# Per-sample Gram products of an embedding interaction: four samples in one matmul, or two matmuls of two samples in the 64-column halves of the array

## The chip, the core and the metric

The kernel runs on one core of a Trainium2 chip. That core has TensorE (PE in the rows; its weight loads are PEld), VectorE (DVE), ScalarE (ACT), GpSimd (POOL) and SyncE (SP), which run their own streams of instructions and wait for each other by semaphores. The metric is the time of one execution on the device in microseconds (us).

## The reference, cut to what matters

There are 512 samples. Each has one dense vector and 26 embedding vectors, all of 128 numbers; the products of all pairs of its 27 vectors, together with the dense vector (twice), go through three layers.

```
e = jnp.stack([tbl_0[ids[:, 0]], ..., tbl_25[ids[:, 25]]], axis=1)     # 512 x 26 x 128
combined = jnp.concatenate([dense_features[:, None, :], e], axis=1)     # 512 x 27 x 128
interactions = jnp.einsum('bfd,bgd->bfg', combined, combined)           # 27 x 27 for each sample
z = jnp.concatenate([dense_features, interactions[:, iu, ju]], axis=1)  # iu, ju: pairs f < g
h = jnp.concatenate([z, dense_features], axis=1)
h = jnp.maximum(h @ W_top1 + b_top1, 0.0)
h = jnp.maximum(h @ W_top2 + b_top2, 0.0)
y = h @ W_top3
```

## The kernel before, in words

The samples are worked through in four tiles of 128 (`TILES`). Vectors reach SBUF on two ways. Eight small tables are read whole at the start and the rows picked out by matmuls with one-hot matrices (`pick`, into the same PSUM banks that later hold the products); the vectors of the other 18 tables (21 in tile 0) are fetched by 75 gathers, which POOL issues one after the other (line 319), tile by tile. A gather may run at most 28 places (`RING`) ahead of the transposes.

For one tile the work goes like this:

- PE transposes the gathered vectors in six groups (`turn`, line 357); DVE copies the even groups into `vecT`, ACT the odd ones (line 511). A group is waited for until its gathers have landed.
- `products` (line 360): `vecT` holds, for each of 32 places, four samples side by side, 32 columns for each. One matmul takes four samples: their 123 columns are the weights, 4 x 26 columns are streamed, and the 27 x 26 blocks on the diagonal are the products that are wanted; the blocks off it mix two samples and aren't used. The data is fp32, and the trace shows each such matmul as two loads of weights and two matmul instructions. Eight matmuls fill one of two PSUM buffers (`gram[0]`, `gram[1]`, two banks each); this is one batch, and a tile has four. From the third on, a batch waits for the copies of the batch two before it.
- `pairs_copy` (line 500): DVE copies the blocks of samples s = 0 and 1 out of `gram` into `pairs`, ACT those of s = 2 and 3, four copies for each s, so eight per engine and batch, 32 per engine and tile (line 505).
- When all copies of a tile are done, ACT makes the rounded upper part `phi` of `pairs` (line 690), DVE the rest `plo` (line 517); PE runs the first layer on both (`layer1`, lines 393 to 417), ACT applies the ReLU, PE transposes, and the second layer follows (`layer2`, line 457).

The first layer of tile t holds the last transposes of tile t+1 between its matmuls (`IN_LAYER1`), and `products` of tile t+1 holds the transposes of tile t's hidden layer, after its second batch (line 379). Tile 3 has nothing behind it: after its products the copies, `phi`, the first layer in two halves of 256 columns and the second layer stand one behind the other. The order on each engine is that in which the code is written. In tile 0, where the picks still run, DVE makes the lower parts of the tables (`table_rest`) and of the first weights (`w1_rest`), ACT the upper ones (`upper`, `w1_upper`), and both have these between their batches of copies.

## Time and profile before

| what | value |
|---|---|
| three timed runs | 130.68, 131.59 and 131.63 us, median 131.59 us |
| profiled execution, its own time as the page gives it (the span) | 130.0 us |
| what the median has beyond that span | 1.6 us |
| busy share of the span | PE 82%, PEld 71%, ACT 66%, DVE 64%, POOL 63% |

The page counts no time for issuing DMAs as busy: POOL shows 63%, though it hands out gathers without a pause. Starts and durations are in us from the start of the span, means of a group in ns. In a row of a timeline or of a group, the bracket or the last field tells how long the engine sat idle before it and what ended that.

### The profile page before, as it was taken

What the parts mean: (1) busy time and instruction counts of PE and PEld (TensorE: products, weight loads), DVE (VectorE), ACT (ScalarE), POOL (GpSimd) and SP (SyncE); (2) the same over time, 40 slices, a digit from 0 to 9 for tenths busy, and PEclk for the clock granted to TensorE, in tenths of its full rate; (3) what the DMA queues carried; (4) which work ended last, traced back from release to release, by engine and by line L of the source; (5) the groups of instructions that cost most, each with busy time, mean ns of one, the idle gap of its engine ahead of it and who ended that gap; (6) DMA issues with size and microseconds to landing.
All of it is one profiled execution on the core that took longest, in us unless ns stands there. A gap on an engine that the chain in (4) does not pass through costs nothing.

```text
span 130.0 us, 2109 instructions
## 1 busy us (share of the span) xinstructions
PE 107.2 (82%) x654; PEld 92.8 (71%) x654; DVE 83.0 (64%) x232; ACT 85.6 (66%) x232; POOL 81.4 (63%) x82
## 2 busy tenths in 40 slices
PE   4909990079997988689999999999979767998992
PEld 4807870067885897588877998779968535997980
DVE  5099400779978989999872887646878310887201
ACT  5645900197897999999964799765999123776130
POOL 2888877778887877878877787877878750000000
PEclk9995999558999999999999999999999999999999
DMA  2799999726899899221122121212212120000000
GB/s 57 219 242 242 247 213 249 192 63 184 204 233 239 171 246 287 59 61 45 26 54 59 42 66 44 57 48 53 64 42 52 52 58 3 0 5 0 0 0 1
DMA packets 7584, 13.58 MB, mean 104 GB/s; under 512 B 2463, under 2 KB 3743, under 8 KB 7575
## 3 DMA queue, kind: packets, MB, share of 16 engines
q1 hardware_dynamic: 5175, 8.54, 26.9%
q0 software_dynamic: 2400, 4.92, 15.0%
q8 instruction: 5, 0.08, 0.3%
q14 instruction: 4, 0.03, 0.1%
HBM read 13.46 MB, written 0.00 MB: 104 GB/s over the span
## 4 chain that ended last, share of the span: by engine, by line
PE 26%; DMA 25%; ACT 15%; POOL 11%; DVE 10%; issue 8%; SPq 1%; POOLq 1%; DVEq 0%; ACTq 0%
DMA raw<-in_tbl 16%; POOL rows L319 11%; PE gram L374 10%; DMA idb<-in_ids_by_field 7%; ACT pairs L505 5%; DVE onehot L527 3%; PE turned L357 3%; PE h1p L409 3%; PE h1p L410 2%; ACT hi L637 2%; ACT wzhi L657 2%; DVE pairs L505 2%; DMA rows<-in_tbl,idx 2%; PE h1p L417 2%; DVE vecT L511 2%
## 5 line engine op out<-in xcount | busy, mean ns | idle before, releaser
L319 POOL DMA_INDIRECT rows<-in_tbl,idx x75 | 80.6, 1075 | 24.0 <-issue 22.0
L374 PE MATMUL gram<-vecT 128*123 128x104 f32 x256 | 29.4, 272 | 2.8 <-DVE pairs L505 0.8
L374 PEld LDWEIGHTS gram<-vecT 128*123 128x123 f32 x256 | 28.2, 187 | 4.5 <-issue 1.8
L505 DVE COPY pairs<-gram 27x48 f32<-27x48 f32 (+1 forms) x128 | 26.1, 204 | 7.9 <-PE gram L374 6.1
L505 ACT COPY pairs<-gram 27x48 f32<-27x48 f32 (+1 forms) x128 | 25.0, 195 | 6.3 <-PE gram L374 4.5
L337 PE MATMUL gram<-onehot,hi 125*128 125x512 f32 (+1 forms) x64 | 18.6, 441 | 12.1 <-ACT hi L637 10.3
L527 DVE TENSOR_SCALAR onehot<-idb,rowid 125x512 fp32r<-125x512 int32 (+1 forms) x53 | 20.6, 459 | 12.0 <-DMA idb<-in_ids_by_field 11.9
L337 PEld LDWEIGHTS gram<-onehot,hi 125*128 125x128 f32 x64 | 13.2, 220 | 15.0 <-issue 8.3
L637 ACT CAST hi<-raw 125x1024 fp32r<-125x1024 f32 x8 | 8.4, 1048 | 16.4 <-DMA raw<-in_tbl 16.4
L511 DVE COPY vecT<-turned 128x512 f32<-128x512 f32 (+2 forms) x12 | 11.5, 959 | 7.7 <-PE turned L357 7.6
L342 PE MATMUL gram<-onehot,lo 125*128 125x512 f32 (+1 forms) x64 | 14.9, 374 | 0.2 <-DVE lo L517 0.2
L511 ACT COPY vecT<-turned 128x256 f32<-128x256 f32 (+1 forms) x12 | 10.0, 836 | 7.5 <-PE turned L357 7.5
L357 PE MATMUL turned<-ident,rows 128*128 128x128 f32 x75 | 11.4, 276 | 2.7 <-DMA rows<-in_tbl,idx 2.5
L342 PEld LDWEIGHTS gram<-onehot,lo 125*128 125x128 f32 x64 | 12.0, 193 | 2.3 <-DVE lo L517 0.5
L357 PEld LDWEIGHTS turned<-ident,rows 128*128 128x128 f32 x75 | 8.8, 141 | 5.6 <-DMA rows<-in_tbl,idx 3.6
L517 DVE TENSOR_TENSOR lo<-raw,hi 125x1024 fp32r<-125x1024 f32 x8 | 9.8, 1221 | 3.0 <-ACT hi L637 3.0
L409 PE MATMUL h1p<-wzhi,phi 128*128 128x512 f32 (+3 forms) x28 | 10.4, 378 | 0.4 <-ACT phi L690 0.4
L410 PE MATMUL h1p<-wzlo,phi 128*128 128x512 f32 (+3 forms) x28 | 10.0, 364 | 0.0
L667 ACT COPY vecT<-whole 128x256 f32 (+5 forms) x18 | 8.5, 642 | 0.2 <-ACT whole L661 0.2
L417 PE MATMUL h1p<-wzhi,plo 128*128 128x512 f32 (+3 forms) x28 | 7.2, 372 | 0.0
L643 ACT ACTIVATE distance<-idb,minus_rowid 125x512 f32<-125x512 int32 (+1 forms) x11 | 7.1, 677 | 0.0
L409 PEld LDWEIGHTS h1p<-wzhi,phi 128*128 128x128 f32 (+1 forms) x28 | 5.3, 188 | 1.4 <-ACT phi L690 0.6
(73 smaller groups left out, 104.5 us busy)
## 6 DMA issues: line engine op xcount, KB each, us to landing
raw<-in_tbl SPq DMA_DIRECT2D x8, 480.0 KB
idb<-in_ids_by_field SPq DMA_DIRECT2D x8, 256.0 KB, 5.0
rows<-in_tbl,idx POOLq DMA_INDIRECT x75, 2.9
w1d<-in_W_top SPq DMA_DIRECT2D x2, 256.0 KB, 11.3
w2s<-in_W_top SPq DMA_DIRECT2D x1, 512.0 KB, 6.6
drows<-in_r_dense_features SPq DMA_DIRECT2D x1, 256.0 KB, 9.4
raw<-in_tbl SPq DMA_DIRECT2D x8, 20.0 KB
b2s<-in_b_top SPq DMA_DIRECT2D x1, 128.0 KB, 6.6
```

What stands on the lines that cost most here:

```text
L319: pool.indirect_dma_start(rows[:, place(t, v), :], None, tables[v - 1][:, :], bass.IndirectOffsetOnAxis(ap=idx[:, t, v - 1:v], axis=0)).th ...
L337: nc.tensor.matmul(picked_acc[k][:, b], hi[:, k, c, :], onehot[:, k, c, b], start=(c == 0), stop=False)
L342: last = nc.tensor.matmul(picked_acc[k][:, b], lo[:, k, c, :], onehot[:, k, c, b], start=False, stop=(c == LOTS - 1))
L357: last = nc.tensor.transpose(turned[g % 2][:, n, :], rows[:, place(t, v), :], ident[:, :])
L374: last = nc.tensor.matmul(gram[n % 2][0:FOUR, k, 0:QUADS * SLOTS], four.rearrange("p s v -> p (s v)")[:, 0:FOUR], four[:, :, 0:SLOTS], sta ...
L409: nc.tensor.matmul(acc, phi[0:k, c, :], wzhi[0:k, c, cols], start=False, stop=False)
L410: nc.tensor.matmul(acc, phi[0:k, c, :], wzlo[0:k, c, cols], start=False, stop=False)
L417: last = nc.tensor.matmul(acc, plo[0:k, c, :], wzhi[0:k, c, cols], start=False, stop=(c == ZC - 1))
L505: last = copy(pairs[jm * Q:jm * Q + NV, 0:slots, s * Q + n * BATCH_K:s * Q + (n + 1) * BATCH_K], gram[n % 2][s * Q:s * Q + NV, :, a:a + (s ...
L511: return copy(vecT[:, :, :, span(group)].rearrange("p k s v -> p v s k"), turned[g % 2][:, 0:len(group), :].rearrange("p v (s k) -> p v s ...
L527: nc.vector.tensor_scalar(onehot[:, k, c, b], idb[0:SHARE, k, b], rowid[0:SHARE, c:c + 1], None, AluOpType.is_equal).then_inc(marked_dve, 1)
L637: nc.scalar.copy(hi[:, k, :, :], raw[:, k, :, :]).then_inc(hi_ready, 1)
```

## The change

A product now takes two samples in place of four: 59 columns of weights, 2 x 26 columns streamed. Samples 0 and 1 of a place go into the PSUM partitions 0 to 63 and samples 2 and 3 into 64 to 127, which is one and the other 64-column half of the array. So each place has two matmuls of about half the width both ways, and of the 12 blocks off the diagonal 4 are left. A result takes 64 columns of PSUM rather than 128, so the same two banks hold sixteen places: a tile has two batches of sixteen, one for each buffer, no batch waits for copies inside a tile, and a copy moves 16 x 6 or 16 x 7 elements for each partition rather than 8 x 6 or 8 x 7. There are 16 copies per engine and tile.

```
--- before.py
+++ after.py
@@ -20,7 +20,9 @@
 ZHALF = (ZC + 1) // 2
 BIAS_ROW = Q * (SLOTS - QUADS * (ZC - 1))
 GRP = 4
-FOUR = Q * (QUADS - 1) + NV
+SIDE = 2
+GCOLS = Q * SIDE
+ROWS = Q * (SIDE - 1) + NV
 VPAD = Q
 SHARE = 125
 
@@ -29,7 +31,7 @@
 PICKED = PICKED_FIRST + PICKED_LATER
 NP, NF = len(PICKED), len(PICKED_FIRST)
 ACT_LOTS = [0, 2, 2, 2, 1, 1, 1, 2]
-BATCH_K = 8
+BATCH_K = 16
 GRAMS = TB // QUADS // BATCH_K
 WARM_UP = 21
 
@@ -169,20 +171,17 @@
 
         turned = [pb(f"turned{k}", [128, GRP, TB]) for k in range(2)]
 
-        gram = [pb(f"gram{k}", [128, BATCH_K, 128]) for k in range(2)]
-        picked_acc = [gram[k][:, 0:GRP, :].rearrange("p a b -> p (a b)") for k in range(2)]
+        gram = [pb(f"gram{k}", [128, BATCH_K, GCOLS]) for k in range(2)]
+        picked_acc = [gram[k][:, 0:BATCH // GCOLS, :].rearrange("p a b -> p (a b)") for k in range(2)]
         h1p = pb("h1p", [TB, N1])
         h1Tp = pb("h1Tp", [128, C1, TB])
         h2p = h1Tp[:, 0:N2 // TB, :].rearrange("p a b -> p (a b)")
 
 
 
-        def flat(bank):
-            return bank[:, 0:C1 // 2, :].rearrange("p a b -> p (a b)")
-
-        last_h1p = [h1p[:, 0:N1 // 2], flat(gram[0])]
-        last_h1Tp = [h1Tp[:, 0:C1 // 2, :], gram[1][:, 0:C1 // 2, :]]
-        last_h2p = flat(turned[0])
+        last_h1p = [h1p[:, 0:N1 // 2], picked_acc[0][:, 0:N1 // 2]]
+        last_h1Tp = [h1Tp[:, 0:C1 // 2, :], picked_acc[1][:, 0:N1 // 2].rearrange("p (a b) -> p a b", b=TB)]
+        last_h2p = turned[0][:, 0:N2 // TB, :].rearrange("p a b -> p (a b)")
 
         ids_in = sem("ids_in")
         idb_in = [sem(f"idb_in{k}") for k in range(2)]
@@ -365,17 +364,14 @@
                 for n in range(GRAMS):
                     if t == 0 and n < 2:
                         pe.wait_ge(kept, BEFORE - 1 + n)
-                    if n >= 2:
-
-                        pe.wait_ge(pairs_dve, t * GRAMS + n - 1)
-                        pe.wait_ge(pairs_act, t * GRAMS + n - 1)
                     for k in range(BATCH_K):
-                        four = vecT[:, n * BATCH_K + k, :, :]
-                        last = nc.tensor.matmul(gram[n % 2][0:FOUR, k, 0:QUADS * SLOTS],
-                                                four.rearrange("p s v -> p (s v)")[:, 0:FOUR],
-                                                four[:, :, 0:SLOTS], start=True, stop=True)
+                        for s in range(0, QUADS, SIDE):
+                            few = vecT[:, n * BATCH_K + k, s:s + SIDE, :]
+                            last = nc.tensor.matmul(gram[n % 2][s * Q:s * Q + ROWS, k, 0:SIDE * SLOTS],
+                                                    few.rearrange("p s v -> p (s v)")[:, 0:ROWS],
+                                                    few[:, :, 0:SLOTS], start=True, stop=True)
                     last.then_inc(gram_done, 1)
-                    if n == 1 and hidden_before:
+                    if n == 0 and hidden_before:
                         turn_hidden(t - 1)
 
             def layer1(t, turns=((), ()), acc=h1p[:, :], cols=slice(0, N1), last_hidden=False):
@@ -501,7 +497,7 @@
 
             for jm in range(QUADS):
                 slots = len(range(jm, SLOTS, QUADS))
-                a = s * SLOTS + jm
+                a = s % SIDE * SLOTS + jm
                 last = copy(pairs[jm * Q:jm * Q + NV, 0:slots, s * Q + n * BATCH_K:s * Q + (n + 1) * BATCH_K],
                             gram[n % 2][s * Q:s * Q + NV, :, a:a + (slots - 1) * QUADS + 1:QUADS]
                             .rearrange("p k c -> p c k"))
@@ -603,10 +599,8 @@
             mark(6)
             batch_copies(0, 0)
             table_rest(6)
+            w1_rest(0)
             batch_copies(0, 1)
-            w1_rest(0)
-            batch_copies(0, 2)
-            batch_copies(0, 3)
             mark(7)
             table_rest(7)
             w1_rest(1)
@@ -739,11 +733,9 @@
 
             act.wait_ge(ones_ready, 1)
             batch_copies(0, 0)
+            w1_upper(0)
+            w1_upper(1)
             batch_copies(0, 1)
-            w1_upper(0)
-            batch_copies(0, 2)
-            w1_upper(1)
-            batch_copies(0, 3)
             upper(7)
             pairs_upper(0)
             keep(6)
@@ -760,10 +752,8 @@
                 hidden(t)
                 dense_upper(t + 1)
                 batch_copies(t + 1, 0)
+                hidden_turned(t)
                 batch_copies(t + 1, 1)
-                hidden_turned(t)
-                batch_copies(t + 1, 2)
-                batch_copies(t + 1, 3)
                 pairs_upper(t + 1)
 
             t = TILES - 2
```

Two places in the order. On DVE in tile 0, rows of before, from the lower part of table 6 on (`pairs<-gram` are the copies, `lo` and `wzlo` the lower parts of a table and of the first weights, which both read two SBUF tensors):

```order
L517 TENSOR_TENSOR lo<-raw,hi 125x1024
L505 COPY pairs<-gram 27x7x8 x2
L505 COPY pairs<-gram 27x6x8 x2
L505 COPY pairs<-gram 27x7x8 x2
L505 COPY pairs<-gram 27x6x8 x2
L517 TENSOR_TENSOR wzlo<-w1z,wzhi 128x1024
L505 COPY pairs<-gram 27x7x8 x2
L505 COPY pairs<-gram 27x6x8 x2
L505 COPY pairs<-gram 27x7x8 x2
L505 COPY pairs<-gram 27x6x8 x2
```

And DVE in tile 0 of the changed program, from the same instruction on:

```order
L513 TENSOR_TENSOR lo<-raw,hi 125x1024
L513 TENSOR_TENSOR wzlo<-w1z,wzhi 128x1024
L501 COPY pairs<-gram 27x7x16 x2
L501 COPY pairs<-gram 27x6x16 x2
L501 COPY pairs<-gram 27x7x16 x2
L501 COPY pairs<-gram 27x6x16 x2
L523 TENSOR_SCALAR onehot<-idb,rowid 125x384 x6
```

The two subtractions, which had a batch of copies between them, now follow each other, and one batch of copies stands behind them where two did.

On PE around the products of tile 3, whose end nothing overlaps, rows of before (`turned` are the transposes, `h1Tp<-w2s,h1T` the second layer of tile 2; a program's fp32 matmul is one row entry here and two in the trace):

```order
L427 MATMUL h1Tp<-ident,h 128x128 x4
L357 MATMUL turned<-ident,rows 128x128 x2
L374 MATMUL gram<-vecT 123x104 x32
L457 MATMUL h1Tp<-w2s,h1T 128x256 x4
L393 MATMUL h1p<-wdhi,dhi 128x256
```

And the same place in the changed program:

```order
L423 MATMUL h1Tp<-ident,h 128x128 x4
L356 MATMUL turned<-ident,rows 128x128 x2
L370 MATMUL gram<-vecT 59x52 x64
L453 MATMUL h1Tp<-w2s,h1T 128x256 x4
L389 MATMUL h1p<-wdhi,dhi 128x256
```

The products become 64 matmuls of 59 by 52 in place of 32 of 123 by 104; what stands around them is the same.

## Rows read from the trace of the kernel before

**Rows 1.** The page: busy time of PE, and granted clock in 40 slices of 3.25 us.
```profile
PE 107.2 (82%) x654; PEld 92.8 (71%) x654; DVE 83.0 (64%) x232; ACT 85.6 (66%) x232; POOL 81.4 (63%) x82
...
PE   4909990079997988689999999999979767998992
...
PEclk9995999558999999999999999999999999999999
```

**Rows 2.** Timeline of POOL: start, duration, engine, line, operation, count, idle before.
```profile
53.27 1.34 POOL L319 DMA_INDIRECT rows<-in_tbl,idx  x1 [0.30 <-issue]
...
59.99 2.63 POOL L319 DMA_INDIRECT rows<-in_tbl,idx  x1 [0.31 <-issue]
...
105.30 0.95 POOL L319 DMA_INDIRECT rows<-in_tbl,idx  x1 [0.30 <-issue]
```

**Rows 3.** Waits of POOL: who waited for whom, us in total, times, longest.
```profile
POOL rows L319 <- issue: 22.0, 72, 0.3
```

**Rows 4.** Timeline of PE, 94 to 108.5 us: the transposes that waited for gathers.
```profile
95.71 0.66 PE L357 MATMUL turned<-ident,rows 128*128 128x128 f32 x4 [0.78 <-DMA rows<-in_tbl,idx]
...
102.86 0.44 PE L357 MATMUL turned<-ident,rows 128*128 128x128 f32 x2 [0.91 <-DMA rows<-in_tbl,idx]
...
105.31 0.44 PE L357 MATMUL turned<-ident,rows 128*128 128x128 f32 x2 [0.62 <-DMA rows<-in_tbl,idx]
...
107.81 0.44 PE L357 MATMUL turned<-ident,rows 128*128 128x128 f32 x2 [0.18 <-DMA rows<-in_tbl,idx]
```

**Rows 5.** The chain that ended last, from the last gather on: start, us, what.
```profile
105.30 2.46 DMA rows<-in_tbl,idx
...
108.97 1.95 PE gram L374 x16
...
112.72 3.73 PE gram L374 x32
116.48 0.20 DVE pairs L505
...
118.24 0.63 ACT phi L690
```

**Rows 6.** The same chain in tile 1: PE alone, with full clock.
```profile
74.05 3.42 PE gram L374 x32
77.48 0.87 PE turned L357 x8
78.35 1.73 PE h1Tp L457 x8
```

**Rows 7.** Groups of instructions by shape: count, busy us, mean ns, idle before.
```profile
L374 PEld LDWEIGHTS gram<-vecT 128*123 128x123 f32 x256 | 28.2, 187 | 4.5 <-issue 1.8 <-DVE pairs L505 1.8 <-DVE vecT L511 1.0
L505 DVE COPY pairs<-gram 27x56 f32<-27x56 f32 x64 | 13.2, 206 | 7.0 <-PE gram L374 6.1
L505 DVE COPY pairs<-gram 27x48 f32<-27x48 f32 x64 | 12.9, 201 | 0.9
L511 DVE COPY vecT<-turned 128x512 f32<-128x512 f32 x8 | 8.7, 1092 | 3.4 <-PE turned L357 3.3
L457 PEld LDWEIGHTS h1Tp<-w2s,h1T 128*128 128x128 f32 x24 | 4.3, 190 | 0.5
L517 DVE TENSOR_TENSOR plo<-pairs,phi 128x512 fp32r<-128x512 f32 x4 | 2.8, 690 | 2.1 <-ACT phi L690 2.1
L517 DVE TENSOR_TENSOR plo<-pairs,phi 128x384 fp32r<-128x384 f32 x4 | 2.3, 564 | 0.0
L511 DVE COPY vecT<-turned 128x256 f32<-128x256 f32 x3 | 1.9, 642 | 4.3 <-PE turned L357 4.3
```

**Rows 8.** Timeline of DVE, 48 to 66 us: subtractions that read two SBUF tensors.
```profile
52.57 1.23 DVE L517 TENSOR_TENSOR wzlo<-w1z,wzhi 128x1024 fp32r<-128x1024 f32 x1
...
59.45 1.22 DVE L517 TENSOR_TENSOR lo<-raw,hi 125x1024 fp32r<-125x1024 f32 x1
60.59 1.22 DVE L517 TENSOR_TENSOR wzlo<-w1z,wzhi 128x1024 fp32r<-128x1024 f32 x1
```

**Rows 9.** Timeline of PE in tile 0: the first products and the pick behind them.
```profile
45.83 3.66 PE L374 MATMUL gram<-vecT 128*123 128x104 f32 x32 [0.54 <-ACT vecT L511]
...
55.61 1.68 PE L337 MATMUL gram<-onehot,hi 125*128 125x384 f32 x8 [1.05 <-DVE pairs L505]
```

More of the change, by code:

```diff
@@ L22 @@
 GRP = 4
[L23 removed]
+SIDE = 2
+GCOLS = Q * SIDE
+ROWS = Q * (SIDE - 1) + NV
 VPAD = Q
@@ L170, in dlrm_tower @@
         turned = [pb(f"turned{k}", [128, GRP, TB]) for k in range(2)]
-        gram = [pb(f"gram{k}", [128, BATCH_K, 128]) for k in range(2)]
-        picked_acc = [gram[k][:, 0:GRP, :].rearrange("p a b -> p (a b)") for k in range(2)]
+        gram = [pb(f"gram{k}", [128, BATCH_K, GCOLS]) for k in range(2)]
+        picked_acc = [gram[k][:, 0:BATCH // GCOLS, :].rearrange("p a b -> p (a b)") for k in range(2)]
         h1p = pb("h1p", [TB, N1])
```

41 lines of the change are left out of this document (15 added, 26 removed).

## The prediction

> **What bounds the kernel now.** I read the page first: PE is busy for 82% of the span [rows 1], so a change of PE's products looks as if it must count. The next view says otherwise. In the timeline of POOL a gather takes 0.95 us and the next follows 0.30 us later [rows 2], and the waits of POOL show only this issue time, 22.0 us over 72 gathers, and next to nothing for other engines [rows 3]. So POOL hands out gathers at 1.25 us each without a pause from the start to 106.25 us, whatever PE does: that sets the time up to there. The timeline of PE before that point agrees: its last groups of transposes waited 0.78, 0.91, 0.62 and 0.18 us for gathers [rows 4], so PE has 0.78 + 0.91 + 0.62 + 0.18 = 2.49 us of room in tiles 1 and 2. The last view is the chain of waits from the last gather on: issued at 105.30, landed 2.46 us later, the products of tile 3 begin at 108.97, `phi` begins at 118.24 [rows 5], and the rest runs to 130.0. Of the products in the other tiles only what goes beyond the room counts; those of tile 3 stand in the open, 118.24 - 108.97 = 9.27 us from the first product to `phi`. The sum is about these 9.27 us.
>
> What they are made of: with full clock 32 product instructions take 3.42 us, 0.107 us each [rows 6]. The first batch, 16 instructions, takes 1.95 us [rows 5], so 0.24 us pass between the last one's turn and the end; copies start 0.03 us later. Batches three and four start when the copies of the first are done, 112.72, and end 3.73 us later, 116.45; the last eight copies run from 116.48 to 118.24, 0.22 us each [rows 5].
>
> **What an instruction of half the width costs.** No row has one. A load of 123 columns and two passes over 104 columns need 0.107 us. The transposes, with 128 columns of weights, take 0.87 / 8 = 0.109 us, and the second layer, whose 256 streamed columns make the stream the longer part, 1.73 / 8 = 0.216 us, 0.84 ns for each column [rows 6]. By that, 104 streamed columns need 0.088 us, less than 0.107: the load sets the pace of the products, at 0.107 / 123 = 0.87 ns a column. For 59 columns that gives 0.0513 us (the stream of 52 would need 0.044). Lower bound: the two halves of the array load and stream side by side, 0.0257 us. Upper bound: nothing falls with the columns, 0.107 us. Between them stands the slope of the loads' own durations, 187 ns for 123 columns and 190 for 128 [rows 7], 0.6 ns a column, which takes 38 ns off for 64 columns less: 0.069 us. I take 0.0513 us, since the stretch of 32 products is the row nearest to it, and call the price p. A tile then has 128 instructions in place of 64: 128 x 0.0513 = 6.57 us of PE against 64 x 0.107 = 6.85.
>
> **What a copy of twice the size costs.** DVE's two sizes, 48 and 56 elements, take 201 and 206 ns [rows 7], so 0.6 ns an element; 52 more give 31 ns. `plo` on the same engine goes from 564 to 690 ns for 128 elements, 1.0 ns each; the copy into `vecT`, also strided and out of PSUM, from 642 to 1092 ns for 256 elements, 1.76 ns each [rows 7]. Bounds for a mean of 104 elements: 235 and 295 ns. I take 1.0 ns, 256 ns, because over 8 elements a slope is poorly seen and `plo` is contiguous like the copy's output; with the 14 ns between copies (1.76 / 8 less 206), eight take 2.16 us, bounds 1.99 and 2.47. Per tile DVE falls from 32 x 0.22 = 7.0 us to 4.3, and ACT alike. In tiles 0 to 2 that is worth nothing by itself, for POOL's gathers cover it; without that cover it would be worth up to 2.7 us a tile.
>
> **The sum for tile 3.** No batch waits for copies now, the first batch's copies are done well before the second batch ends, and only the last eight stand open: 108.97 + 128 x p + 0.24 + 0.03 + 2.16 = 117.97, then `phi`, against 118.24: **0.26 us earlier**. The 0.23 us that batch three waited is gone, and so is 0.28 of PE, but the copies left at the end are 0.40 longer. As a rule for any p from 0.034 up: the shift is 128 x (p - 0.0534). The second layer of tile 2 and three matmuls of the first layer follow the products on PE as before and end before `phi`.
>
> **Tiles 0 to 2.** PE's products of tiles 1 and 2 keep their length. In tile 0 PE waits for copies today and the pick behind them starts at 55.61, after 1.05 us of waiting [rows 9]; that wait goes, the pick starts up to 2.9 us earlier, and POOL hides it. What isn't hidden: DVE's subtractions that read two SBUF tensors hold up the gather that starts under them. At 59.99 one took 2.63 us rather than 0.95 while `lo` and `wzlo` ran from 59.45 to 61.81; at 53.27 one took 1.34 under the `wzlo` of 52.57 [rows 2, 8]. These gathers set the time, so such a delay goes through to the end. The change moves four such subtractions against POOL's beat, and in tile 0 two of them now stand one behind the other. Each new meeting costs between 0 and about 1.1 us; as the worst one (1.68 us) may also vanish, I enter 0 with 0.9 us either way.
>
> **Together** the span is 130.0 - 0.26 = 129.7 us. The median of the runs lies 1.6 us above the profiled span (the lowest 0.7), so I forecast 131.59 - 0.26 = **131.3 us**, no change within 1%, which is about what a measurement of this kernel can tell. Its own range: p from 0.045 to 0.060 shifts it by -1.1 to +0.8, the copies by -0.2 to +0.3, POOL by 0.9 either way; not all at once, 130.1 to 132.6.
>
> **Rival 1, faster: the two halves run side by side.** p is then 0.0257, and the copies become the bound: first batch done at 108.97 + 1.64 + 0.27 = 110.88, sixteen copies of 0.27 behind it, `phi` at 115.20, 3.04 us earlier: 128.6 us. For it: the two matmuls of a place share no column of the array and no partition of the output. Against it: loads and matmuls come from one queue in the order load, matmul, load, matmul of the same half, then the other half, and no row shows two loads at once. It has a price of its own. PE would outrun the gathers; the wait of 0.78 us at 95.71 [rows 4] would grow by the 3.4 us that tile 2's products shrink, and more. PE stood idle in slices 6 and 7 of the page and the granted clock then read 0.5 in slices 8 and 9 [rows 1]. A slice at half clock takes 1.6 us back, and the room behind that wait is 0.91 + 0.62 + 0.18 = 1.71, so 0 to 1.5 us: 128.6 to 130.1. The Trainium skill (TensorEngine Tiling (Array Packing), Key Properties) says that different tiles can execute their loads and matmuls in parallel; by that rule this rival is the outcome, and no row here shows a tile smaller than the array.
>
> **Rival 2, slower: the price doesn't fall with the columns.** From p = 0.0635 on the result is over 1% slower (1.29 us in tile 3). At 0.069, the loads' own slope, tile 3 costs 2.0 us, and tiles 1 and 2 take 8.83 us of PE rather than 6.85, together 3.96, of which 2.49 find room: 131.59 + 2.0 + 1.5 = 135.1 us. At 0.107 it is 6.9 in tile 3, 13.7 - 2.49 = 11.2 in tiles 1 and 2 and 3.9 in tile 0, where the products would end at 59.5: 153.6 us. For it: twice the instructions. Against it: the stretch in [rows 6] is paced by columns wherever rows allow a comparison.
>
> **Rival 3, much slower: a load no longer runs beside a matmul.** Then p is 0.0513 + 0.044 = 0.095 and the same sum gives 5.3 in tile 3, 8.1 in tiles 1 and 2 and about 2.4 in tile 0: 147.4 us. Against it: today 256 loads are busy for 28.2 us [rows 7], 0.110 us each, beside matmuls that come every 0.107. The Trainium skill (TensorE: Matmul & The Clock Gate, Part 3) says that a load overlaps matmuls in flight only when its row group differs. Here all use all 128 rows, so by that rule this rival holds, but today's loads, with all rows too, overlap: the trace disagrees, and I give it little.
>
> **Chances.** Forecast 0.48, rival 1 0.30, rival 2 0.17, rival 3 0.05. Faster by over 1% (under 130.3): 0.27 of rival 1 and 0.08 of the forecast's lower end, 0.35. Slower by over 1% (over 132.9): 0.16 of rival 2, 0.05 of rival 3, 0.02 of the forecast, 0.23. Within 1%: 0.42. The range for 8 in 10 takes in rival 1 with a favourable beat of POOL and rival 2 to somewhat under its 0.069 price: 128.3 to 134.0; outside lie some 0.05 below and 0.14 above.
>
> **What would show it.** In the chain of waits the 64 product instructions of a batch in tile 3: 3.3 us (forecast), 1.6 (rival 1), 4.4 or more (rival 2), 6.1 (rival 3). DVE's copies of 96 and 112 elements: 252 and 260 ns, sixteen to a tile and engine. The stretch from first product to `phi`: 9.0 us. POOL's last gather at 105.3, give or take 0.9; if it comes later than that with PE waiting for nothing, the subtractions did it, and if the transposes of tile 3 wait for no gather, PE's room was used up. The forecast is wrong if p lies outside 0.045 to 0.060, or if POOL's end moves by more than 0.9.

## The result, and the profile after

| kernel | runs | median | ratio to before, 95% interval |
|---|---|---|---|
| before | 130.68 to 132.10 us, 4 | 131.61 us | |
| changed | 125.44 to 127.99 us, 4 | 126.97 us | 0.963 [0.956, 0.970] |

The ratios here and below leave out executions that ran disturbed, the medians do not, and where no ratio stands too few were left for one. The change made the kernel 4.6 us faster; the forecast was 131.3 us with a range from 128.3 to 134.0. The profiled execution of the changed kernel has a span of 126.2 us (its own time is 127.99, the slowest of the four), against 130.0.

The page of the changed kernel answers to [rows 1]:

```profile
PE 98.9 (78%) x910; PEld 82.1 (65%) x910; DVE 73.2 (58%) x168; ACT 75.6 (60%) x168; POOL 80.7 (64%) x82
...
PE   4809995049999889848999999849969756796992
...
PEclk9985699955999999999999999975799999999999
```

There are 256 more PE instructions, and yet PE is busy 8.3 us less. New is a fall of the granted clock in the slices 27 to 29 (82 to 91 us).

The chain of waits of the changed kernel from the last gather on (start, us, what) answers to [rows 5]:

```profile
104.51 2.47 DMA rows<-in_tbl,idx
...
108.17 1.96 PE gram L370 x64
110.15 0.26 DVE pairs L501
...
114.24 0.27 DVE pairs L501
114.53 0.63 ACT phi L684
```

Before, PE's third and fourth batch stood in this chain. Now PE leaves it after the first batch, and sixteen copies of DVE follow (the first and the last are shown). From the first product to `phi` it is 114.53 - 108.17 = 6.36 us; before, 9.27: 2.91 us less, where the forecast had 0.26 and rival 1 had 3.04. The last gather starts 0.79 us earlier (104.51 against 105.30 [rows 2]), and from `phi` to the end it is 11.6 us against 11.8. Together 3.8 us, the difference of the spans.

The timelines of PE and of DVE in tile 3 show why (start, duration, engine, line, operation, count, idle before):

```profile
108.17 3.68 PE L370 MATMUL gram<-vecT 128*59 128x52 f32 x128 [0.72 <-issue]
```

```profile
110.15 4.34 DVE L501 COPY pairs<-gram 27x112 f32<-27x112 f32 x16 [3.22 <-PE gram L370]
```

All 128 product instructions are done at 111.85, when DVE has done six of its sixteen copies. DVE has no idle time between them, so its copies set the end. Their durations, in the groups by shape (count, busy us, mean ns), answer to [rows 7]:

```profile
L370 PEld LDWEIGHTS gram<-vecT 128*59 128x59 f32 x512 | 15.9, 145 | 3.4 <-issue 2.9 <-DVE vecT L507 0.5
L501 DVE COPY pairs<-gram 27x112 f32<-27x112 f32 x32 | 8.5, 264 | 7.9 <-PE gram L370 7.5
L501 DVE COPY pairs<-gram 27x96 f32<-27x96 f32 x32 | 8.0, 251 | 0.4
```

251 and 264 ns, where 252 and 260 were forecast.

POOL's timeline, the three gathers that answer to [rows 2]:

```profile
51.56 1.26 POOL L318 DMA_INDIRECT rows<-in_tbl,idx  x1 [0.30 <-issue]
...
58.27 1.16 POOL L318 DMA_INDIRECT rows<-in_tbl,idx  x1 [0.31 <-issue]
...
104.51 0.95 POOL L318 DMA_INDIRECT rows<-in_tbl,idx  x1 [0.30 <-issue]
```

The gather that took 2.63 us under two subtractions is gone; the one in its place takes 1.16. DVE's timeline has the two subtractions that it meets:

```profile
57.39 1.22 DVE L513 TENSOR_TENSOR lo<-raw,hi 125x1024 fp32r<-125x1024 f32 x1
58.52 1.22 DVE L513 TENSOR_TENSOR wzlo<-w1z,wzhi 128x1024 fp32r<-128x1024 f32 x1
```

It begins at 58.27, 0.88 us into `lo`, and ends at 59.43, 0.82 us behind the end of `lo`, while `wzlo` still runs.

Last, PE in tile 2, where the clock fell, and the waits for gathers that answer to [rows 4]:

```profile
83.78 0.69 PE L356 MATMUL turned<-ident,rows 128*128 128x128 f32 x2 [2.07 <-DMA rows<-in_tbl,idx]
84.12 1.63 PE L413 MATMUL h1p<-wzhi,plo 128*128 128x512 f32 x3
85.68 3.45 PE L370 MATMUL gram<-vecT 128*59 128x52 f32 x64
89.06 1.12 PE L423 MATMUL h1Tp<-ident,h 128*128 128x128 f32 x4
90.11 1.96 PE L370 MATMUL gram<-vecT 128*59 128x52 f32 x64
...
102.10 0.44 PE L356 MATMUL turned<-ident,rows 128*128 128x128 f32 x2 [1.89 <-DMA rows<-in_tbl,idx]
```

PE, quicker now, waited 2.07 us for a gather, and the first batch behind that took 3.45 us at half clock (1.2 of 2.4 GHz) where the second took 1.96. It cost nothing in this execution: PE waited another 1.89 us for a gather at 102.10.

### The profile page after: what moved, and what is told of

It is laid out like the page before. It is cut to its first block, busy times and chain, and to the rows that moved or that the text cites. A ratio compares the mean times of both kernels' runs of the same rounds, so it can differ in the third digit from the quotient of the medians.

```text
span 126.2 us, 2469 instructions
## 1 busy us (share of the span) xinstructions
PE 98.9 (78%) x910; PEld 82.1 (65%) x910; DVE 73.2 (58%) x168; ACT 75.6 (60%) x168; POOL 80.7 (64%) x82
## 4 chain that ended last, share of the span: by engine, by line
DMA 26%; POOL 26%; DVE 15%; issue 12%; PE 12%; ACT 5%; SPq 1%; POOLq 1%; DVEq 0%
POOL rows L318 26%; DMA raw<-in_tbl 17%; DMA idb<-in_ids_by_field 8%; DVE pairs L501 6%; DVE onehot L523 5%; PE gram L370 3%; DVE lo L513 3%; DMA rows<-in_tbl,idx 2%; ACT distance L637 2%; PE turned L445 1%; PE gram L341 1%; ACT vecT L661 1%; POOLq L128 1%; DVE wzlo L513 1%; PE h1p L405 1%
## 5 line engine op out<-in xcount | busy, mean ns | idle before, releaser
L336 PE MATMUL gram<-onehot,hi 125*128 125x512 f32 (+1 forms) x64 | 19.2, 448 | 13.4 <-ACT hi L631 6.4
L501 DVE COPY pairs<-gram 27x112 f32<-27x112 f32 (+1 forms) x64 | 16.5, 258 | 8.3 <-PE gram L370 7.5
L501 ACT COPY pairs<-gram 27x112 f32<-27x112 f32 (+1 forms) x64 | 15.2, 238 | 6.5 <-PE gram L370 5.8
L370 PEld LDWEIGHTS gram<-vecT 128*59 128x59 f32 x512 | 15.9, 145 | 3.4 <-issue 2.9
L370 PE MATMUL gram<-vecT 128*59 128x52 f32 x512 | 16.6, 229 | 1.4 <-issue 0.7
L356 PE MATMUL turned<-ident,rows 128*128 128x128 f32 x75 | 12.1, 284 | 6.6 <-DMA rows<-in_tbl,idx 6.1
L341 PE MATMUL gram<-onehot,lo 125*128 125x512 f32 (+1 forms) x64 | 16.3, 401 | 0.3 <-DVE lo L513 0.3
L341 PEld LDWEIGHTS gram<-onehot,lo 125*128 125x128 f32 x64 | 13.0, 210 | 2.8 <-DVE lo L513 0.6
L413 PE MATMUL h1p<-wzhi,plo 128*128 128x512 f32 (+3 forms) x28 | 7.9, 400 | 0.0
## 6 DMA issues: line engine op xcount, KB each, us to landing
w1d<-in_W_top SPq DMA_DIRECT2D x2, 256.0 KB, 11.6
```

Of the source, the lines that this page charges most:

```text
L336: nc.tensor.matmul(picked_acc[k][:, b], hi[:, k, c, :], onehot[:, k, c, b], start=(c == 0), stop=False)
L341: last = nc.tensor.matmul(picked_acc[k][:, b], lo[:, k, c, :], onehot[:, k, c, b], start=False, stop=(c == LOTS - 1))
L356: last = nc.tensor.transpose(turned[g % 2][:, n, :], rows[:, place(t, v), :], ident[:, :])
L370: last = nc.tensor.matmul(gram[n % 2][s * Q:s * Q + ROWS, k, 0:SIDE * SLOTS], few.rearrange("p s v -> p (s v)")[:, 0:ROWS], few[:, :, 0:SL ...
L501: last = copy(pairs[jm * Q:jm * Q + NV, 0:slots, s * Q + n * BATCH_K:s * Q + (n + 1) * BATCH_K], gram[n % 2][s * Q:s * Q + NV, :, a:a + (s ...
```

## The experiments

Four questions. **Halves:** is it the alternation between the two halves of the array that makes a product cheap (0.027 us an instruction), and what do the larger batches add? **Meetings:** are the earlier gathers due to the place of DVE's subtractions? **Clock:** what does its fall cost? **By what rule** does a gather wait for DVE? In the table, "beyond" is what gathers 31 to 45, counted from 0, take beyond 0.947 us each, an undisturbed one's duration (they run while PE does tile 0's last stretch and the start of tile 1's work); "tail" is first product of tile 3 to `phi`. Both are from the profiled execution. Kernels of one letter, a set, ran side by side on one chip.

| kernel | set | median, us | ratio to before | beyond, us | last gather, us | tail, us |
|---|---|---|---|---|---|---|
| before | | | | 2.52 | 105.30 | 9.27 |
| changed | | 126.97 | 0.963 [0.956, 0.970] | 0.95 | 104.51 | 6.36 |
| changed, again | A | 127.86 | 0.962 [0.956, 0.968] | 0.96 | 102.34 | 8.36 |
| one half, then the other | A | 129.96 | 0.975 [0.966, 0.984] | 1.02 | 103.66 | 8.82 |
| halves, batches of eight | A | 132.16 | | 4.27 | 105.38 | 8.14 |
| quarters | A | 133.05 | 1.004 [0.999, 1.010] | 2.08 | 103.67 | 7.55 |
| subtractions left out | B | 126.58 | 0.973 [0.964, 0.982] | 0.32 | 102.62 | 6.36 |
| before, again | B | 131.43 | 0.999 [0.994, 1.005] | 3.45 | 105.01 | 9.27 |
| first weights put back behind | B | 128.75 | 0.983 [0.977, 0.990] | 3.51 | 105.21 | 6.36 |
| PE kept busy | B | 128.38 | 0.979 [0.972, 0.987] | 1.07 | 102.76 | 6.37 |
| subtractions in pieces | C | 130.50 | | 0.55 | 99.69 | 6.36 |
| PE kept busy longer | C | 127.32 | 0.969 [0.962, 0.976] | 0.85 | 102.80 | 6.37 |
| both | C | 128.51 | 0.965 [0.955, 0.975] | 0.45 | 103.56 | 6.37 |
| changed, a third time | C | 127.27 | 0.970 [0.964, 0.975] | 0.98 | 103.45 | 7.34 |
| before with the new order | D | 131.88 | 0.997 [0.991, 1.002] | 1.93 | 104.58 | 9.27 |
| before in pieces | D | 135.11 | | 0.62 | 102.50 | 9.27 |
| changed in pieces again | D | 125.63 | 0.950 [0.943, 0.957] | 0.54 | 101.46 | 6.36 |
| late ones in pieces | E | 126.36 | 0.957 [0.953, 0.962] | 0.72 | 101.80 | 6.36 |
| early ones in pieces | E | 127.09 | 0.964 [0.959, 0.968] | 1.54 | 103.69 | 6.36 |

The kernel before had medians of 132.45 (A), 131.72 (B), 131.47 (C), 132.13 (D) and 131.69 us (E).

### Halves

**The changed kernel again**, nothing edited.

> The changed kernel itself, for a second profile and as the base of the next three. The theory that the two halves of the array run side by side (call it SIDE) expects the products of tile 3 at 0.027 us an instruction again, 6.4 us from the first product to phi against 9.27 before, and the rest of the gain, about 1 to 2 us, from the point at which POOL's last gather starts: earlier than in the kernel before (105.3 us) by 0.5 to 2 us. The rival (call it SMALL), that a load and matmul of half the width are simply that cheap wherever they stand, expects the same here. If the last gather starts no earlier than before and the time is still under 128.3 us, a third cause is at work.

127.86 us. The tail is 8.36 us here: the clock fell once more, under the products of tile 3, which is taken up below.

**One half, then the other.** The same 128 instructions, batches and copies, with the two loops exchanged:

```
-                    for k in range(BATCH_K):
-                        for s in range(0, QUADS, SIDE):
+                    for s in range(0, QUADS, SIDE):
+                        for k in range(BATCH_K):
```

> The changed kernel with the two loops of products exchanged: all sixteen matmuls of samples 0 and 1 first, then the sixteen of samples 2 and 3; the same instructions, banks and copies. SIDE: consecutive matmuls then share a half, no load can run beside another's, 0.054 us an instruction: first product to phi in tile 3 takes 128 x 0.054 + 0.27 + 2.16 = 9.4 us in place of 6.4, so the time is about 3.0 us over the changed kernel's, 129.5 to 130. SMALL: nothing changes, 0.027 us an instruction and 6.4 us. The forecast of the prediction (0.051 us an instruction wherever it stands) would see 9.0 us here and in the changed kernel alike.

PE's timeline in tile 3:

```profile
107.52 6.59 PE L370 MATMUL gram<-vecT 128*59 128x52 f32 x128 [0.72 <-issue]
```

6.59 us in place of 3.68, at full clock and with no other edit. From start to start, instructions in one half follow each other every 54 ns in this trace; in the changed kernel's they start 36 ns after one of the same half and 18 ns after one of the other, 54 for two. The tail is 8.82 us, 2.46 longer (9.4 us was expected), and the median is 2.1 us above the changed kernel's of the same set. So what makes a product cheap is that neighbours lie in different halves.

**Halves in batches of eight.** The kernel before with two matmuls a place, in the old batches, places in PSUM and order of tile 0:

```
-                        last = nc.tensor.matmul(gram[n % 2][0:FOUR, k, 0:QUADS * SLOTS], ...
+                        for s in range(0, QUADS, SIDE):
+                            few = vecT[:, n * BATCH_K + k, s:s + SIDE, :]
+                            last = nc.tensor.matmul(gram[n % 2][s * Q:s * Q + ROWS, k, 0:SIDE * SLOTS], ...
```

> One part of the change alone: matmuls of two samples in the two halves, but batches of eight, four to a tile, and the 32 copies of 48 and 56 elements per engine and tile of the kernel before. SIDE: products as fast as in the changed kernel, so the copies are the bound in tile 3: 32 x 0.027 + 0.27 = 1.1 us to the first copy, then 32 x 0.2175 = 7.0 us, 8.1 us from first product to phi: 1.2 us less than before, 1.7 us more than the changed kernel. If the halving of the copies counted for nothing, it would be 6.4 us as in the changed kernel; if it were all of the gain, 9.3 as before.

```profile
109.07 1.94 PE L376 MATMUL gram<-vecT 128*59 128x52 f32 x64 [0.72 <-issue]
111.96 1.08 PE L376 MATMUL gram<-vecT 128*59 128x52 f32 x32 [0.95 <-DVE pairs L507]
113.72 1.07 PE L376 MATMUL gram<-vecT 128*59 128x52 f32 x32 [0.68 <-DVE pairs L507]
```

PE is as quick as in the changed kernel and then waits 0.95 and 0.68 us for copies; DVE's 32 copies take 6.99 us where sixteen of twice the size take 4.34. The tail is 8.14 us: the two halves alone bring 1.13, the larger batches a further 1.78. The gathers are no better than before's (4.27 beyond), and the median is near the kernel before's of the same set, 132.16 against 132.45 us.

**Quarters.** One sample to a product, each in its 32 columns (`SIDE = 1` in the changed kernel).

> One sample to a matmul: 27 columns of weights, 26 streamed, in the four 32-column quarters of the array, so twice the instructions again, 256 in a tile; same batches of sixteen places and the same copies (at a pitch of 32 columns in place of 64). In the changed kernel a matmul starts 18 ns after one of the other half and 36 ns after one of its own. If those 18 ns are what a load and a matmul need to be issued, a matmul here takes 18 + about 10 to 18 ns, a place 0.11 to 0.18 us or more, and tile 3 needs 6.4 to 8.3 us from first product to phi. If they come from the columns of the load (59 columns, 54 ns for two instructions), a place takes half as long as now, 0.055 us, and the copies alone set the time: 0.9 + 0.27 + 4.3 = 5.5 us.

```profile
107.84 1.26 PE L370 MATMUL gram<-vecT 128*27 128x26 f32 x128 [0.72 <-issue]
111.42 1.71 PE L370 MATMUL gram<-vecT 128*27 128x26 f32 x128 [2.33 <-issue]
115.15 2.50 PE L453 MATMUL h1Tp<-w2s,h1T 128*128 128x256 f32 x5 [2.02 <-issue]
```

128 instructions take 1.26 us, 10 ns each, but then PE stands for 2.33 and 2.02 us with nothing that the profile shows to wait for. With its pause, an instruction costs (111.42 - 107.84) / 128 = 28 ns and (115.15 - 111.42) / 128 = 29 ns, no less than in halves (27), and there are twice as many. The rows fit a PE that uses up instructions faster than they arrive; no run tested that. The clock was at half from 110.8 to 121.0, the stretch from `phi` to the end took 15.7 us rather than 11.8, and nothing was won.

### Meetings

**Subtractions left out.** In the changed kernel the lower parts of tables 6 and 7 and of the first weights are not made, and PE uses the upper parts in their place:

```
-            table_rest(6)
-            w1_rest(0)
...
-            table_rest(7)
-            w1_rest(1)
-            w1_rest(2)
-            w1_rest(3)
```

> The changed kernel without six subtractions of DVE in tile 0, each of which reads two SBUF tensors: the lower parts of tables 6 and 7 and all lower parts of the first layer's weights for the pairs; PE takes the upper parts in their place (as many matmuls). Theory MEET: a gather that starts under such a subtraction waits for its end, and that moves POOL's last gather and the time with it. In the two profiles of the changed kernel gathers 31 to 45 took 0.95 and 0.96 us more than their 0.947 each, of which DVE's one-hot work makes some 0.2 to 0.35. MEET expects 0.2 to 0.5 us here and the time 0.5 to 0.8 us under the changed kernel's (127 to 128 us). Rival FREE: these delays come from something else (DMA traffic, instruction loads), and 0.9 to 1.0 us stay.

Without them the gathers lose 0.32 us there rather than 1.0. So these subtractions cost the changed kernel at most some 0.7 us of POOL's time, and the kernel before 2.2 to 3.1. The execution times don't show the 0.7: 126.58 us is 0.973 of before in this set, where the changed kernel has 0.962 to 0.970 in three others, and no run has the two side by side.

**The kernel before, again.**

> The kernel before itself, for a second profile. In its first one gathers 31 to 45 took 2.52 us over their 0.947 each, against 0.95 and 0.96 in the changed kernel. If the change's new order of DVE in tile 0 is what lowers that, 1.5 us or more stand here again; if 2.52 was chance, it can be under 1. From the first product of tile 3 to phi: 9.27 us again, if the granted clock is full there.

The loss is there again, 3.45 us, with one gather of 2.62 at 60.17.

**First weights put back behind.** The changed kernel with one line moved back:

```
             table_rest(6)
-            w1_rest(0)
             batch_copies(0, 1)
+            w1_rest(0)
             mark(7)
```

> The changed kernel with one subtraction of DVE in tile 0, the lower part of the first weights, put back behind the second batch of copies, so that the two subtractions don't follow each other. MEET: other meetings, so that POOL's gathers 31 to 45 take another time over 0.947 each, anything from 0.5 to 3 us; the time moves by as much against the changed kernel's 127 to 128 us. FREE: unchanged, 0.95 us and 127 to 128 us. PE's products keep 0.027 us an instruction.

Two gathers of POOL's timeline, and the subtractions of DVE's:

```profile
54.14 1.89 POOL L318 DMA_INDIRECT rows<-in_tbl,idx  x1 [0.30 <-issue]
...
57.66 2.62 POOL L318 DMA_INDIRECT rows<-in_tbl,idx  x1 [0.30 <-issue]
```

```profile
53.99 1.22 DVE L513 TENSOR_TENSOR wzlo<-w1z,wzhi 128x1024 fp32r<-128x1024 f32 x1
...
57.12 1.21 DVE L513 TENSOR_TENSOR lo<-raw,hi 125x1024 fp32r<-125x1024 f32 x1
58.25 1.21 DVE L513 TENSOR_TENSOR wzlo<-w1z,wzhi 128x1024 fp32r<-128x1024 f32 x1
```

The gather of 2.62 us is back, and the loss with it: 3.51 us. The ratio is 0.983 where the changed kernel's, in three other sets, is 0.962 to 0.970; in its own set the kernel without the subtractions took 2.2 us less. The tail is untouched. One gather began at 54.14 and ended at 56.03, 0.82 us behind the end of `wzlo` (55.21); the other began at 57.66, 0.54 into `lo`, and ended at 60.28, 0.82 behind the end of the second subtraction (59.46).

**Before with the new order.** The converse: the kernel before, with the changed order in tile 0 alone.

```
             table_rest(6)
+            w1_rest(0)
             batch_copies(0, 1)
-            w1_rest(0)
             batch_copies(0, 2)
...
             batch_copies(0, 0)
+            w1_upper(0)
+            w1_upper(1)
             batch_copies(0, 1)
-            w1_upper(0)
             batch_copies(0, 2)
-            w1_upper(1)
             batch_copies(0, 3)
```

> The kernel before, with four samples to a product and batches of eight, and in tile 0 alone the changed kernel's order: on DVE the first piece of the first weights' lower part directly behind that of table 6, on ACT both upper parts of the weights ahead of the second batch of copies. Nothing else is changed. Theory (half of what the forecast missed is the place of DVE's subtractions against POOL's gathers): gathers 31 to 45 take about 1.0 us over 0.947 each in place of 2.5 to 3.5, the last gather begins about 1.5 us earlier than before's, tile 3 keeps its 9.27 us, and the time is 1 to 2 us under the kernel before. Rival (the order is worth nothing by itself; the gathers come earlier because PE's products in tile 0 end earlier): 31 to 45 stay at 2.5 to 3.5 and the time is the kernel before's within 0.6 us.

Here the theory as I had put it fell: the time is the kernel before's within 0.9%. The timeline of PE in tile 0, and then that of POOL:

```profile
55.21 3.20 PE L374 MATMUL gram<-vecT 128*123 128x104 f32 x16 [2.06 <-DVE pairs L505]
```

```profile
63.50 1.96 POOL L319 DMA_INDIRECT rows<-in_tbl,idx  x1 [0.30 <-issue]
65.77 1.69 POOL L319 DMA_INDIRECT rows<-in_tbl,idx  x1 [0.30 <-PE turned L357]
```

The copies now stand behind two subtractions, and PE's fourth batch, which waits for them, starts at 55.21 in place of 52.60. The granted clock then reads 0.5 from 55.7 to 59.1 us, and the batch takes 3.20 us for 1.97. DVE gets the last batch late, waits 1.54 us for it, and its last subtractions move against POOL's beat to where two other gathers meet them. The products of tile 1 start later too, at 73.07 us in place of 69.96, and ahead of tile 3's products the transposes no longer wait for gathers, where before they waited 0.91, 0.62 and 0.18 [rows 4]: PE's room is used up. So the order helped here only together with batches that wait for no copies: the kernel before gains nothing from it.

### Clock

In the changed kernel's second profile the clock fell at 91.3 us and once more at 105.0, under tile 3's products. PE's timeline there:

```profile
106.40 6.13 PE L370 MATMUL gram<-vecT 128*59 128x52 f32 x128 [0.72 <-issue]
```

and a window table of the same profile (from:to, its length, busy time and instructions of PE, PEld, DVE, ACT, POOL, granted clock, DMA share, GB/s):

```profile
101.00:105.00 4.00, 2.56 (x14) 1.29 (x12) 0.89 (x2) 0.84 (x3) 1.89 (x2) 0.99 0.21 49
105.00:108.00 3.00, 2.28 (x34) 1.91 (x36) 0.00 (x0) 1.01 (x2) 0.00 (x0) 0.50 0.03 5
108.00:112.00 4.00, 4.00 (x90) 4.00 (x88) 2.02 (x8) 1.91 (x8) 0.00 (x0) 0.53 0.00 0
```

PE was busy for 2.56 of the 4 us ahead of it, and then the products ran at half clock, 6.13 us for 3.68; the tail is 2.0 us longer. In the third profile part of them did, and the tail is 0.98 longer. The fall behind 80 us is in all three profiles of the changed kernel and in neither of the two of the kernel before.

**PE kept busy.** Transposes of the identity into free banks fill PE's waits ahead of tile 3; first 16 + 2 + 4 + 2 of them and ten more by the products, then:

```
+FILL = {(3, 1): 16, (3, 3): 16, (3, 4): 4}
...
+                if (t, g) in FILL:
+                    fill(g % 2, FILL[t, g])
...
+                if t == TILES - 1:
+                    fill(0, 4)
```

> The changed kernel with transposes of the identity that nobody reads, put where PE waits in tile 3: 16 before the second group's gathers, 2, 4 and 2 before the last three, 4 before the hidden layer's transposes and 6 ahead of the products. Theory CLOCK: since PE now outruns the gathers it stands idle more, the granted clock falls to half somewhere between 80 and 112 us, and where it falls in tile 3's products it costs: in the second profile of the changed kernel they took 5.91 us at half clock in place of 3.46. With PE kept busy the clock stays full in tile 3, first product to phi 6.4 us, and the median falls by 0.5 to 1.5 us against the changed kernel's. Rival: the extra transposes delay the real ones (up to 0.7 us in all) and the clock falls anyway or costs nothing: the same time or 0.5 us more.

> The changed kernel with transposes of the identity into banks that are free, as filler in tile 3's turn: sixteen ahead of each of two groups of transposes that wait for gathers, three ahead of the transposes of the hidden layer of tile 2, four ahead of the products. Their results are overwritten. Theory (it is PE's idle stretch ahead of tile 3 that lowers the granted clock, and the price is paid only where the low clock meets tile 3's products): full clock from 104 us on in the profile, products of tile 3 in 3.46 us, first product to phi 6.4, and the time level with the changed kernel's better runs, 0 to 1 us under its median of the same call. Rival: the fillers put back the groups that they stand ahead of; the products then start more than 4.1 us after the last gather begins, and the time is 0.5 to 1.5 us above the changed kernel's.

In the first, PE still stood idle for 2.49 us from 98.8 on, the clock fell at 101.1, and the fillers close to the products put these back: they began 5.5 us after the last gather, 3.7 to 4.1 in the changed kernel's three profiles. The second did what it was to do, full clock from 61.7 us on:

```profile
98.50 1.91 PE L348 MATMUL turned<-ident 128*128 128x128 f32 x16
101.93 0.44 PE L364 MATMUL turned<-ident,rows 128*128 128x128 f32 x2 [1.52 <-DMA rows<-in_tbl,idx]
...
107.20 2.00 PE L380 MATMUL gram<-vecT 128*59 128x52 f32 x66 [0.24 <-ACT vecT L519]
```

but its products began 4.4 us after the last gather (4.0 in the changed kernel of the same set), and the median is the changed kernel's of the same set, 127.32 and 127.27 us. So the price of the fall is seen in single profiles, 0, 2.0 and 1.0 us, and buying it back this way cost about as much.

### By what rule a gather waits

If a gather waits for one instruction of DVE, shorter instructions should shorten the wait. Each subtraction in four pieces:

```
-                rest(lo[:, k, :, :], raw[:, k, :, :], hi[:, k, :, :]).then_inc(lo_ready, 1)
+                for c in range(0, LOTS, LOTS // PIECES):
+                    c = slice(c, c + LOTS // PIECES)
+                    last = rest(lo[:, k, c, :], raw[:, k, c, :], hi[:, k, c, :])
+                last.then_inc(lo_ready, 1)
```

and the same for `wzlo`; first in the changed kernel, with the fillers as well, and beside the changed kernel for a third time.

> The changed kernel with each of DVE's subtractions that make the lower parts of tables and first weights cut into four pieces along the free axis (256 elements for one of 1024). By the rows of the changed kernel, 1024 elements take 1223 ns and 512 take 686 ns, so a piece of 256 would take about 0.42 us and four of them 1.68. Theory (a gather that starts under a subtraction waits for that instruction's end, and for no more): a gather then loses at most some 0.4 us a meeting. What gathers 31 to 45 take beyond 0.947 us each falls from 0.95 to about 0.3 to 0.6, gathers 0 to 30 from 5.1 - 7.3 to about 3 to 5, and the time comes out 1 to 2.5 us under the changed kernel of the same call. Rival: the gather waits for a stretch in which DVE is done with its row of subtractions, or for each piece in turn; then the sums stay or grow (31 to 45: 0.95 to 1.5), and the time is the changed kernel's or up to 1 us above it.

> The changed kernel with the subtractions in four pieces and with the fillers of PE together. By the two theories the gains add: 1 to 3 us under the changed kernel of the same call. By their rivals: between the changed kernel's time and 2.5 us above it. If only one of the theories holds, this kernel stands at the better of the two alone, or above it.

> The changed kernel as it is, to stand beside the three others on one chip. All theories: 126 to 128.5 us, ratio to the kernel before about 0.96 to 0.97; gathers 31 to 45 about 1.0 us over 0.947 each, first product of tile 3 to phi 6.4 us if the clock is full there.

In the profiles the theory holds: four pieces take 1.43 us where the whole took 1.22, and gathers 31 to 45 lose 0.45 to 0.72 us in all five kernels that have these pieces behind 45 us. The best profile has a span of 121.6 us and its last gather at 99.69. The times do not follow: the executions fall into two groups, 123.8 and 126.73 us the one, 130.46 to 131.47 the other four. With the fillers as well they lie between 125.68 and 131.68 us, median 128.51, against 127.27 for the changed kernel beside them: the two gains do not add. So four more kernels: the pieces in the kernel before, whose profiles show full clock from 33 us on, the changed one again, and then the late and the early subtractions alone (tables 6 and 7 and the weights; tables 0 to 5).

> The kernel before with each subtraction of the tables' and first weights' lower parts in four pieces. It tells whether the wide spread of the changed kernel with such pieces (123.8 to 131.5 us) comes from PE's clock, which does not fall in the kernel before, or from the meetings of pieces and gathers. Theory A (the clock): here the pieces give a steady gain, 1.5 to 3 us under the kernel before, spread under 2 us. Theory B (a gather that meets a row of short DVE instructions either passes after one of them or waits for the whole row, as one of 3.41 us did in the kernel with both edits): the times spread over 4 us or more, from some 3 us under the kernel before to 2 us above it, and in the profile some gathers take 1.0 to 1.3 us and others up to 3.5.

> The changed kernel with the subtractions in four pieces once more, to see in a second profile what its slower executions have. Theory A: the granted clock falls in tile 3's products (5 to 6 us for 3.46) and gathers 0 to 30 stay at 3.4 to 4. Theory B: gathers 0 to 30 take 5 to 8 us over 0.947 each, with single gathers of 2 to 3.5 us beside rows of short DVE instructions, and the last gather begins after 103 us.

> The changed kernel with only DVE's last subtractions of tile 0 in four pieces: those of tables 6 and 7 and of the first weights. Tables 0 to 5, which fall into the first 45 us, stay whole. Theory (the wide spread of the kernel with all of them in pieces comes from rows of short DVE instructions that keep a gather waiting in the first 45 us, as one of 3.41 us at 10.2 did): gathers 31 to 45 take about 0.55 us over 0.947 each in place of 1.0, gathers 0 to 30 are the changed kernel's 5 to 7.3, the times lie within 3 us of each other, and their median is 126.5 to 127, some 0.5 us under the changed kernel's 127.3 to 127.9. Rival (the spread comes from the pieces of the last ones): the times spread over 5 us or more, part of them at 130 to 131.5.

> The counterpart: only the subtractions of tables 0 to 5 in four pieces, those of tables 6 and 7 and of the weights whole. Theory: the times fall into two groups as with all in pieces, about 124.5 to 126.5 and 130 to 131.5, with gathers 31 to 45 at about 1.0 us over 0.947 each and gathers 0 to 30 at 3.4 to 5.5 in an execution of the lower group. Rival: one group within 3 us, 125.5 to 127.5.

The kernel before with pieces has two groups as well, 129.2 to 129.7 us and 134.3 to 136.2. PE's clock does not tell them apart: an execution of 134.34 us has a mean granted clock of 0.961, one of 129.70 us 0.960. The changed one again: 124.5 to 125.8 us four times, 131.0 and 131.6 twice. With the late ones alone the times lie within 3.4 us (125.44 to 128.84), with the early ones alone within 1.6. So in six executions each neither part shows the two groups by itself, and both my theory and its rival for the last pair failed. The pieces need not be the cause at all: beside them the kernel before, without pieces, had executions from 130.03 to 136.06 us. No profile fell into an execution of the upper group; its cause stays open. Not even a long wait at the start tells the groups apart, for one stands in the profile of the early ones, whose six times are close together (POOL and DVE by start):

```profile
9.89 1.42 DVE L514 TENSOR_TENSOR lo<-raw,hi 125x256 fp32r<-125x256 f32 x4
10.01 3.81 POOL L319 DMA_INDIRECT rows<-in_tbl,idx  x1 [0.30 <-issue]
11.24 2.46 DVE L524 TENSOR_SCALAR onehot<-idb,rowid 125x512 fp32r<-125x512 int32 x6
```

This gather ended at 13.82, behind the four pieces and behind the row of one-hots that ends at 13.70, so pieces are no safe cure. The late ones alone gave 126.36 us, 0.957 [0.953, 0.962] of before, against the changed kernel's 0.962 to 0.970 in three other sets. That may be half a per cent better; the intervals overlap, and no run shows the two side by side.

## Why the prediction was wrong

- **What bounds the kernel** was right. POOL gave out gathers without a pause again; of the tiles before the last only the gathers counted, and the tail was the place to look.
- **The price p of an instruction of half width** failed, and with it the sum. I took 0.0513 us from a stretch of instructions that all use the whole array, where one has to follow the other. That price is right for that case: in one half after the other, 54 ns. With halves in turn it is (1.96 - 0.24) / 64 = 0.027 us, rival 1's 0.0257. The nearest row was nearest in width and far in what decides, whether neighbours share columns of the array. My reason against rival 1, that all come from one queue in order, is a statement on issue, not on execution, and should have taken no chance from it. This step put right alone gives rival 1's 128.6 us, still inside the range; what lies below that is, as far as the profiles show, the POOL term.
- **The Trainium skill** (TensorEngine Tiling (Array Packing), Key Properties) has different tiles load and multiply in parallel; the steps of 36 and 18 ns agree. By its other rule (TensorE: Matmul & The Clock Gate, Part 3), a load overlaps only when its row group differs, this kernel would have been far slower; loads of all 128 rows, busy for 145 ns each, overlapped here too, with an instruction every 27 ns, so the trace disagrees.
- **The copies** were right, 258 ns on average for 256. By rival 1's sum 16 copies of 0.27 behind the first batch make 4.32 us; measured 4.34. Its `phi` was 3.04 us earlier against 2.91 measured.
- **The clock**, priced in rival 1 at 0 to 1.5 us, fell as said there, after a longer wait for gathers: it cost 0, 2.0 and 1.0 us in three profiles. The 2.0 lies outside the price, which did not think of a fall under tile 3's own products.
- **The POOL term** failed too. I entered 0 with 0.9 either way, as if where gathers and subtractions meet were chance. In the first pair of profiles the last gather starts 0.79 us earlier, inside that bound; between the mean of the two profiles before and the three of the changed kernel, gathers 31 to 45 lose 2.99 - 0.96 = 2.0 us less and the last gather starts 105.16 - 103.43 = 1.7 us earlier. (Gathers 0 to 30 lose 6.4 and 5.5 us in the two before and 7.3, 5.1 and 6.3 in the three, so its start scatters by itself.) Part of this could have been worked out. Of the 44 gathers from 31 to 45 that took 1.05 us or more in the 18 profiles with subtractions there, 43 ended 0.812 to 0.823 us behind the end of one. So a held gather is set to DVE's beat; from there on it is 1.25 us a gather, and DVE's own row of instructions decides where the next meeting falls. In four profiles with the old order on DVE (before, twice; batches of eight; first weights put back) a gather begins 0.54 us into the `lo` of table 7 and is held through two subtractions, 2.6 us; in seven of the nine with the new order and that `lo` whole it begins 0.87 to 0.88 us into it and is held through one, 1.16 (quarters: 0.20 into it, 1.83 us; before with the new order: 1.20 into it, 1.96 us). That is 1.5 of the 2.0 us. What could not have been worked out is that the gather at 0.54 is held through both subtractions; no run explains it. The Trainium skill (SBUF — State Buffer, SBUF: two separate sides) says that VectorE and GpSimd share a port pair by an exclusive lock, which a VectorE instruction with two SBUF inputs holds for its whole length against a GpSimd one that reads SBUF; the constant 0.82 us agrees, and the gathers held through two instructions go beyond it.
- **Slips in the working.** The prediction has POOL hand out gathers at 1.25 us each without a pause, but the 75 of the kernel before take 9.6 us beyond 0.947 each: hold-ups were a term of its rows, and not a small one. It bounds a meeting at 1.1 us beside one that cost 1.68. The three items under the sum for tile 3 (0.23 + 0.28 - 0.40) make 0.11 us, not 0.26; the sum itself holds by its terms. The slices in which PE stood idle ahead of the half clock are 7 and 8 of the page, not 6 and 7. The last two move nothing in the forecast.
- **Rivals 2 and 3** did not occur: PE needs less, not more.

The sum with both terms put right afterwards, from these same profiles: 131.6 - 2.9 - 1.7 + 0 to 2.0 for the clock = 127.0 to 129.0 us; medians 126.97, 127.86 and 127.27.

## What to carry to other kernels

Before pricing a narrower matmul, look at which columns of the array its neighbours in the instruction stream use: two instructions in different halves take 54 ns together, what a single one takes when its neighbours lie in the same half, and the order of two loops decides it. When an engine then becomes faster than its supply, price what it will wait for next and what its clock does in that wait. Where a queue that sets the time is held up by another engine's instructions, follow the beat from the last hold-up on: where the next meeting falls can be worked out, though what it costs not always, and a gain in it need not survive when only the order is carried over.

## What the runs showed of the hardware

- fp32 products of 59 by 52: 54 ns from start to start within one half of the array, 36 and 18 ns in turn when the halves alternate; of 27 by 26 in quarters, 10 ns, and then pauses of 2.0 to 2.3 us, 28 to 29 ns an instruction with the pause.
- A gather issued by POOL that is held up by a DVE subtraction of two SBUF tensors ends 0.82 us behind it. What lets it slip between two subtractions that follow each other, or not, stays open: it was held through both four times when it began 0.54 us into the first, and slipped through when it began at 0.87, but also at 0.20 (quarters), 0.24 (early ones in pieces) and 0.51 (one half, then the other).
- Cut into pieces, these subtractions gave executions in two groups, some 5 us apart, with the same instructions on the same chip; whether the pieces made the groups is not shown.
